# Chunk 0's field_x half loaded, half copied on the chip, and eleven f32 matmuls around its first layer

**Profiler page.** How to read it: one execution, slowest core, us unless ns; L and a number is a source line. 1 busy time by engine, 2 the same in 40 slices (tenths; PEclk the granted TensorE clock), 3 DMA queues, 4 the chain that set the end, 5 groups by cost and what they waited for, 6 DMA issues and landing times.

```text
span 639.5 us, 6292 instructions
## 1 busy us (share of the span) xinstructions
PE 598.6 (94%) x1990; PEld 368.2 (58%) x1990; DVE 546.4 (85%) x526; ACT 329.2 (51%) x382; POOL 493.7 (77%) x307
## 2 busy tenths in 40 slices
PE   0177899999999999999999999999999999999998
PEld 0034556665666666665756666666656666666453
DVE  2246899999999999999999999999999999999530
ACT  4133555556556545555555566455555555554213
POOL 6765789998989898888989898888889884656230
PEclk9988899999999999999999999999999999999899
DMA  6589997989899899789797979788997969902000
GB/s 233 131 232 254 246 253 181 231 196 256 205 245 211 244 233 290 178 234 204 203 230 191 232 193 239 171 226 171 267 195 199 240 167 225 207 8 71 0 1 0
DMA packets 59881, 122.97 MB, mean 192 GB/s; under 512 B 40024, under 2 KB 43096, under 8 KB 47597
## 3 DMA queue, kind: packets, MB, share of 16 engines
q1 hardware_dynamic: 53748, 117.67, 73.0%
q0 software_dynamic: 5120, 1.29, 1.9%
q10 hardware_dynamic: 980, 3.63, 1.6%
HBM read 120.58 MB, written 1.97 MB: 192 GB/s over the span
## 4 chain that ended last, share of the span: by engine, by line
PE 86%; DMA 5%; SPq 3%; POOL 2%; issue 1%; ACT 1%; DVE 1%; ACTq 0%
PE acc L697 81%; DMA pair_x<-x_scratch 4%; PE acc L725 3%; POOL looked_up L312 1%; SPq L399 1%; PE zp L779 1%; SPq L363 1%; ACT z_hi L510 1%; DVE z L612 1%; PE spare L739 1%; DVE whole L612 0%; PE x_psum L739 0%; PE acc L739 0%; PE hidden L739 0%; DMA bases_sb<-in_bases 0%
## 5 line engine op out<-in xcount | busy, mean ns | idle before, releaser
L323 POOL TENSOR_TENSOR z_lo<-z,z_hi 128x1024 fp32r<-128x1024 f32 x142 | 339.9, 2395 | 84.5 <-ACT z_hi L510 82.1
L697 PE MATMUL acc<-whole,w_whole 128*128 128x512 f32 (+1 forms) x542 | 254.3, 604 | 0.0
L510 ACT ACTIVATE z_hi<-z 128x1024 fp32r<-128x1024 f32 x142 | 150.4, 1059 | 189.3 <-DVE z L612 152.0
L312 POOL DMA_INDIRECT looked_up<-in_table,rows_all x160 | 153.1, 957 | 33.0 <-issue 25.4
L697 PE MATMUL acc<-z_hi,w_hi 128*128 128x512 f32 (+1 forms) x442 | 170.5, 467 | 2.4 <-ACT z_hi L510 2.4
L612 DVE TENSOR_TENSOR whole<-field_x,hidden 128x1024 f32<-128x1024 f32 x144 | 163.7, 1155 | 10.3 <-ACT hidden L488 5.6
L697 PEld LDWEIGHTS acc<-whole,w_whole 128*128 128x128 f32 (+1 forms) x542 | 102.6, 192 | 106.5 <-issue 100.2
L697 PE MATMUL acc<-z_lo,w_hi 128*128 128x512 f32 (+1 forms) x442 | 139.7, 397 | 4.3 <-DVE z_lo L621 4.1
L697 PE MATMUL acc<-z_hi,w_lo 128*128 128x512 f32 (+1 forms) x442 | 138.2, 394 | 0.0
L612 DVE TENSOR_TENSOR z<-field_x,hidden 128x1024 f32<-128x1024 f32 x112 | 135.9, 1214 | 0.0
L697 PEld LDWEIGHTS acc<-z_hi,w_hi 128*128 128x128 f32 (+1 forms) x442 | 84.0, 190 | 53.0 <-issue 34.4
(11 more groups left out here) (46 smaller groups left out, 143.4 us busy)
## 6 DMA issues: line engine op xcount, KB each, us to landing
field_x<-x_scratch SPq DMA_DIRECT2D x80, 512.0 KB, 10.0
field_x<-x_scratch SPq DMA_DIRECT2D x160, 256.0 KB, 11.9
pair_x<-x_scratch SPq DMA_DIRECT2D x15, 1170.0 KB
pair_x<-x_scratch SPq DMA_DIRECT2D x17, 468.0 KB
pair_x<-x_scratch SPq DMA_DIRECT2D x16, 234.0 KB
field_x<-in_w ACTq DMA_DIRECT2D x2, 1280.0 KB, 9.3
looked_up<-in_table,rows_all POOLq DMA_INDIRECT x160, 8.2
x_scratch<-looked_up SPq DMA_DIRECT2D x32, 40.0 KB, 11.7
```

The costliest lines, as they stand in the source:

```text
L312: pool.indirect_dma_start(looked_up[0:n, u, j], None, table, bass.IndirectOffsetOnAxis(ap=rows_all[0:n, at:at + 1], axis=0),).then_inc((ga ...
L323: nc.gpsimd.tensor_tensor(z_lo[at, LO.slot(s.c, unit), 0:unit.n], z[at, Z.slot(s.c, unit), 0:unit.n], z_hi[at, HI.slot(s.c, unit), 0:unit. ...
L510: nc.scalar.activation(z_hi[at, slot, 0:unit.n], src, ACT.Copy).then_inc(hi_ready, 1)
L697: done = nc.tensor.matmul(dst, w[at, k], v[at, k], start=start and k == 0, stop=stop and k == unit.n - 1)
```

**Old kernel.**

| what | value |
|---|---|
| time, median of 3 runs | 637.13 us (636.8 to 637.63) |
| the profiled execution | 641.3 us, span 639.5 us |
| TensorE (PE) busy | 598.6 us, 94% of the span |
| VectorE (DVE) busy | 546.4 us, 85% |
| GpSimd (POOL) busy | 493.7 us, 77% |
| ScalarE (ACT) busy | 329.2 us, 51% |
| steady stretch, 100 to 600 us | PE busy 500.00 of 500 us, granted clock 1.00, DMA share 0.81 |
| 16 to 24 us | PE 0, DMA share 0.32, 48 GB/s |
| 32 to 40 us | PE busy 6.15 of 8 us, granted clock 1.00, DMA share 0.88, 242 GB/s |
| 40 to 48 us | PE busy 6.24 of 8 us, granted clock 0.79, DMA share 0.90, 224 GB/s |
| 48 to 56 us | PE busy 5.56 of 8 us, granted clock 0.79, DMA share 1.02, 262 GB/s |
| 64 to 80 us | PE busy 13.60 of 16 us, granted clock 0.89, DMA share 0.91, 245 GB/s |

**Computes.**

```python
e = jnp.stack([tbl_0[ids[:, 0]], tbl_1[ids[:, 1]], ..., tbl_38[ids[:, 38]]], axis=1)   # 512 x 39 x 16
h = x
for i, (W, b) in enumerate(zip(Ws, bs)):
    z = jnp.einsum('bfd,bgd->bfgd', x, h)
    cur = jax.nn.relu(jnp.einsum('bfgd,fgl->bld', z, Wr) + b[None, :, None])   # l: 128 channels
    if i != n - 1:
        h, direct = cur[:, :64], cur[:, 64:]
    else:
        direct = cur
    outs.append(direct)
z = jnp.concatenate(outs, axis=1).sum(-1)
h = jnp.maximum(jnp.concatenate([z, dense_ctx], axis=1) @ W_top1 + b_top1, 0.0)
h = jnp.maximum(h @ W_top2 + b_top2, 0.0)
y = h @ W_top3
```

**Change tried.** Of chunk 0's field_x, partitions 0 to 31 (LOW) and 32 to 63 (HIGH) are loaded, in five parts of four tiles each; partitions 96 to 127 and 64 to 95 are copied from them, eight of the ten copies by ScalarE and two by VectorE. The loads of LOW parts 0, 1 and 2 stand ahead of chunk 0's pair_x in the queue, the others behind it, and the stores of chunk 1 are split in two and stand among them. TensorE runs eight f32 matmuls of already converted weights into an unused PSUM bank ahead of chunk 0's layer 0, and three behind it. The diff, cut to its core:

```diff
--- before.py
+++ after.py
@@ -118,10 +118,20 @@
         return self.done(c, u) - self.slots
-FIRST_PARTS = 2
 PART = 2
 FIELD_PARTS = len(LAYER[1]) // PART
 assert FIELD_PARTS * PART * UNIT == TILES
+LOW, HIGH = (0, 96, 0), (32, 64, 1 + HALF)
+FIRST_COPIES = {"ACT": ((LOW, 0), (LOW, 1), (LOW, 2), (HIGH, 1), (LOW, 3), (HIGH, 3), (LOW, 4), (HIGH, 4)),
+                "DVE": ((HIGH, 0), (HIGH, 2))}
+IDLE = (8, 3)
+ACT_COPIES = (1, 2, 1, 1)
+ACT_COPIES_BEHIND = (2, 3, 4)
 WHOLE = Ring("N", WHOLE_SLOTS)
 Z = Ring("S", Z_SLOTS)
@@ -249,6 +259,10 @@
         pair_x_loaded = [sem("pair_x_part0_loaded"), sem("pair_x_part1_loaded")]
         first_rest_loaded = sem("first_rest_of_pair_x_loaded")
         field_x_loaded = [[sem(f"field_x{u}_part{g}_loaded") for g in range(FIELD_PARTS)] for u in range(2)]
+        first_loaded = {(block, part): sem(f"field_x0_of_chunk0_rows{block[0]}_part{part}_loaded")
+                        for block in (LOW, HIGH) for part in range(FIELD_PARTS)}
+        first_copied_act = sem("first_copied_act")
+        first_copied_dve = sem("first_copied_dve")
         w_staged = [sem(f"w{layer}_staged") for layer in range(3)]
         w0_folded = sem("w0_folded")
         first_z_ready = sem("first_z_ready")
@@ -283,6 +297,7 @@
         TOP_LOADS = 7
         STORE_INC = 5 * 16
+        EARLY_INC = 3 * 16
         PAIR_X_INC = 16
         FIELD_X_INC = len(BLOCKS) * 16
@@ -296,6 +311,11 @@
             if c == 0:
                 return first_z_ready, len(LAYER[0])
             return made(STEPS[c - 1], LAYER[0][-1])
+        def first_block(block, part, at):
+            t0 = part * PART * UNIT
+            return field_x[at:at + 32, 0, t0:t0 + PART * UNIT]
         block = ctx.enter_context(nc.Block())
...
+            def store_early(c):   # store_x(c) up to the gathers 0 to 4, three stores (EARLY_INC)
...
+            def store_late(c):    # the gathers 5 to 9, two stores
...
@@ -398,6 +423,13 @@
                     dst = field_x[first:end, u, t0:t0 + n]
                     sp.dma_start(dst.rearrange("p t c -> p (t c)"), src).then_inc(field_x_loaded[u][part], 16)
+            def load_first(of, part):
+                dst = first_block(of, part, of[0])
+                src = bass.AP(x_dram.tensor, (of[2] + part * PART * UNIT) * COLS,
+                              [[0, 32], [1, PART * UNIT * COLS]])
+                sp.dma_start(dst.rearrange("p t c -> p (t c)"), src).then_inc(first_loaded[of, part], 16)
             def load_top():
                 for dst, src in ((wt1_sb, wt1[0:2 * P].rearrange("(k p) n -> p k n", p=P)),
@@ -406,16 +438,26 @@
                                  (wt3_sb[:], wt3), (bt1_sb[:], bt1), (bt2_sb[:], bt2)):
                     sp.dma_start(dst, src).then_inc(top_loaded, 16)
-            store_x(0)
+            store_early(0)
+            sp.wait_ge(x_stored[0], EARLY_INC)
+            load_first(LOW, 0)
+            store_late(0)
+            load_first(LOW, 1)
+            load_first(LOW, 2)
             sp.wait_ge(x_stored[0], STORE_INC)
             for part in range(2):
                 load_pair_x(0, part)
-            sp.wait_ge(first_rest_loaded, PAIR_X_INC)
-            for part in range(FIELD_PARTS):
-                load_field_x(0, 0, part)
-                if part == FIRST_PARTS - 1:
-                    store_x(1)
+            store_early(1)
+            sp.wait_ge(pair_x_loaded[1], PAIR_X_INC)
+            load_first(HIGH, 0)
+            load_first(HIGH, 1)
+            store_late(1)
+            load_first(HIGH, 2)
+            for part in range(3, FIELD_PARTS):
+                load_first(LOW, part)
+                load_first(HIGH, part)
             sp.wait_ge(x_stored[1], STORE_INC)
@@ -541,13 +583,28 @@
                     act.wait_ge(summed2, s.c)
                 relu(direct2[:], acc_of(2, s)[:], cin_b_sb[:, 2:3]).then_inc(drained[2], 1)
+            copies = iter(FIRST_COPIES["ACT"])
+            def first_copy(n):
+                for _ in range(n):
+                    of, part = next(copies)
+                    act.wait_ge(first_loaded[of, part], 16)
+                    nc.scalar.activation(first_block(of, part, of[1]), first_block(of, part, of[0]), ACT.Copy
+                                         ).then_inc(first_copied_act, 1)
+            first_copy(ACT_COPIES[0])
             x_to_psum(0)
+            first_copy(ACT_COPIES[1])
+            first_copy(ACT_COPIES[2])
             act.wait_ge(first_z_used, 1)
             finish_layer0(0, first_acc)
+            first_copy(ACT_COPIES[3])
             for s in STEPS:
                 for i, unit in enumerate(s.units()):
                     high_part(s, unit)
+                    if s.c == 0 and i in ACT_COPIES_BEHIND:
+                        first_copy(1)
                     if i == X_TO_PSUM and s.more:
                         x_to_psum(s.c + 1)
                     if i == DRAIN[2] and s.c >= 1:
@@ -636,6 +693,13 @@
                 dve.wait_ge(drained[2], c + 1)
                 sum_components(1, c, direct2[:], summed2)
+            def wait_first(part):
+                for copied, by in ((first_copied_act, "ACT"), (first_copied_dve, "DVE")):
+                    made = [k for k, (_, p) in enumerate(FIRST_COPIES[by]) if p == part]
+                    if made:
+                        dve.wait_ge(copied, made[-1] + 1)
             def products(s, units):
                 assert all(v.kind != "D" for i, u in enumerate(units) if u.kind == "D"
@@ -662,7 +726,11 @@
                         dve.wait_ge(hidden_ready[1], s.c + 1)
                     part, within = divmod(unit.t0 // UNIT, PART)
                     if unit.layer == 1 and within == 0:
-                        dve.wait_ge(field_x_loaded[s.u][part], (s.turn + 1) * FIELD_X_INC)
+                        if s.c == 0:
+                            wait_first(part)
+                        else:
+                            dve.wait_ge(field_x_loaded[s.u][part], (s.turn + s.u) * FIELD_X_INC)
                     product(s, unit)
                     if i >= SUB_LAG and units[i - SUB_LAG].kind == "D":
                         low_part(s, units[i - SUB_LAG])
@@ -679,6 +747,11 @@
                 tiles = slice(unit.t0, unit.t0 + unit.n)
                 h = x_psum[0:ROWS0].unsqueeze(1).to_broadcast([ROWS0, unit.n, COLS])
                 nc.vector.tensor_tensor(first_z[:, tiles], pair_x[:, tiles], h, ALU.mult).then_inc(first_z_ready, 1)
+            for of, part in FIRST_COPIES["DVE"]:
+                dve.wait_ge(first_loaded[of, part], 16)
+                nc.vector.tensor_copy(first_block(of, part, of[1]), first_block(of, part, of[0])
+                                      ).then_inc(first_copied_dve, 1)
             for s in STEPS:
                 products(s, s.units())
@@ -724,13 +797,23 @@
                 pe.wait_ge(half_ready, s.c + 1)
                 nc.tensor.matmul(acc_of(2, s)[:], w_half[:], half[:], start=False, stop=True).then_inc(half_used, 1)
+            some_weights = w_whole[:, 0:COLS // (UNIT * CHANNELS)].rearrange("p k t l -> p (k t l)")
+            def idle_matmuls(n):
+                for _ in range(n):
+                    nc.tensor.matmul(spare[:], w_whole[:, 0, 0], some_weights, start=True, stop=True)
             pe.wait_ge(w0_folded, 1)
+            pe.wait_ge(w_hi_ready, 3)
+            idle_matmuls(IDLE[0])
             for k, unit in enumerate(LAYER[0]):
                 pe.wait_ge(first_z_ready, k + 1)
                 for t in range(unit.t0, unit.t0 + unit.n):
                     done = nc.tensor.matmul(first_acc[:], staged[0][:, t], first_z[:, t],
                                             start=t == 0, stop=t == TILES0 - 1)
             done.then_inc(first_z_used, 1)
+            idle_matmuls(IDLE[1])
             pe.wait_ge(w_lo_ready, 3)
```

More of the change, by code:

```diff
@@ L354, in _, with store @@
         def _(sp):
[L355 to L367, removed]
+            def store(c, first_row, j0, j1, lanes):
+                n = lanes * CHUNK_B
+                dst = bass.AP(x_dram.tensor, (c * ROWS_X + first_row) * COLS,
+                              [[DIM, n], [LANES * COLS, j1 - j0], [1, DIM]])
+                sp.dma_start(dst, looked_up[0:n, c % 2, j0:j1, :]).then_inc(x_stored[c % 2], 16)
+            def store_early(c):
+                u = c % 2
+                sp.wait_ge(gathered_early[u], (c // 2 + 1) * 16 * WRAP_GATHERS)
+                store(c, 1, 0, WRAP_GATHERS, LANES)
+                store(c, 1 + FIELDS, 0, WRAP_GATHERS, LANES)
                 j, lane = divmod(HALF, LANES)
@@ L371, in store_x @@
                 sp.dma_start(dst, looked_up[lane * CHUNK_B:(lane + 1) * CHUNK_B, u, j, :]).then_inc(x_stored[u], 16)
-                sp.wait_ge(gathered_late[u], (turn + 1) * 16 * (GATHERS - WRAP_GATHERS))
-                store(1 + WRAP, WRAP_GATHERS, GATHERS - 1, LANES)
-                store(1 + (GATHERS - 1) * LANES, GATHERS - 1, GATHERS, LAST_LANES)
+            def store_late(c):
```

(6 more changed lines are left out.)

**After the run.** Change in run time: -0.56%.

| | before | after |
|---|---|---|
| median, 14 executions each | 637.98 us (636.75 to 641.34) | 634.72 us (633.42 to 636.86) |
| ratio, 95% interval | | 0.9944 (0.9928 to 0.9959) |
| the profiled execution | 641.3 us, span 639.5 | 633.63 us, span 631.8 |

The change makes the kernel 3.3 us faster by the medians, 0.56% by the ratio. The two profiled executions lie 7.7 us apart, more than twice as much. That alone says that a pair of profiles is no measure of this change: the one of before is the slowest of its 14, the one of after among the fastest.

A forecast was written before the change was run, and what follows sets the result against it. Before 70 us the transfers on one queue bound the kernel, from about 100 to 600 us busy TensorE. Layer 1, the start and the vanished stall give 5 + 1 + 1 = 7 us: 630.3 us, range 627.0 to 634.0.

The forecast's parts named there:

- the three terms of the sum: Gains from layer 1 of chunk 0, the start, and the stall behind layer 1: 5 + 1 + 1 = 7 us.
- that of layer 1: Chunk 0's layer 1: halving field_x's bytes shortens it by 5 us.
- that of the start: Ahead of chunk 0's layer 1: faster layer 0 worth about 2 us, some 1 us lost to later pair_x.
- The third: Behind chunk 0's layer 1: the stall and slow restart at 68.30 mostly vanish, 1 to 2 us, 1 in the sum.
- Layer 1 takes 18 to 19 us, 5 us less.: Chunk 0's layer 1, some 23.5 us before, takes 18 to 19 us with field_x's bytes halved, 5 us less.
- its strongest rival: Before 70 us: ScalarE's copies and late HIGH parts delay roundings and products, TensorE cools; ends at 639 us; slower 0.04.
- Warm matmuls make layer 0 shorter, and pair_x comes 1 us later, so 1 us is won at the start.: Chunk 0's layer 0: seven tiles nearer 0.90 than 1.27 us, about 2 us; two field_x parts ahead of pair_x cost 1.
- The stall for pair_x and the slow restart vanish, 1 to 2 us, of which 1 in the sum.: At 68.30 us: TensorE's 2.36 us stand and slow restart mostly vanish, if chunk 1's pair_x lands about 10 us sooner.
- The slow restart: TensorE after its 2.36 us stand: 0.85 us for two fp32r matmuls, against 0.45 undisturbed.
- What is brought forward arrives at the end.: TensorE is busy from about 100 to 600 us, so work brought forward at the start should arrive at the end.
- The stalls: Chunk 0's layer 1 waits 2.87 us for field_x; the next layer 0 4.68 for pair_x, then TensorE stands 2.36.

**Why the prediction was right in its direction and too large.**

The forecast was 630.3 us, some 7 us below the 637.13 us then known for the kernel before, with a range of 627.0 to 634.0; measured were 634.72 us, just outside it, a gain of 3.3 us from a median of 637.98 over 14 executions (ratio 0.9944, interval 0.9928 to 0.9959). A second session gave a ratio of 0.9922 (0.9894 to 0.9949), 5.0 us. Layer 0 and layer 1 below are those of chunk 0 where no chunk is named.

**The main cause of the gain** is the new way of loading chunk 0's field_x: half of it is loaded, and part of that ahead of pair_x; the idle matmuls have no part that can be measured. With the new loading and its copies but no idle matmuls the ratio to before was 0.9938, with the eleven idle matmuls alone 0.9992. Two terms bring it. Layer 1 no longer waits for arriving field_x: it took 23.09 and 24.22 us in two profiles of before, and 20.81 in all three profiles with the new loading and its copies. And what follows, layer 0 of chunk 1 and layer 2 of chunk 0, took 25.01 and 23.64 us before and 20.8 us after, since pair_x of chunk 1 is there before VectorE needs it: its load was issued at 47.9 and 48.8 us before and at 38.8 and 41.3 after. No run separates the halving from the new order. By size the halving is the larger part: it takes 2.6 MB out of the queue, and the three parts of rows 0 to 31 that moved ahead of pair_x, into a time when the DMA share had been 0.32, are another 0.8 MB.

**The main cause of the missing part** is the price of the copies. With all ten left out and layer 0 not held up, the kernel took 629.26 us, a ratio of 0.9842 beside 0.9922 for the whole change on the same chip: by those ratios 10.1 and 5.0 us of gain, so the copies take back about half. With only the four late ScalarE copies left out, layer 1 fell from 20.81 to 17.63 us, 3.2 us. Another 1.3 to 1.7 us lie between layer 0 and layer 1, where a copy on VectorE stands ahead of the first product (4.0 us in the mean of the two profiles of the change and 4.45 with the four left out, against 2.75 without any copy). One wait shows how the four cost their 3.2 us: a product ready at 47.93 us was rounded at 51.39, behind two copies of 1.91 us; GpSimd's z_lo and then TensorE had to follow.

Two of the three terms of the sum failed, that of layer 1 (5 us forecast, 2.9 measured) and that of the start (1 us forecast, a loss of 2.1 measured). The third was too small and hid part of it (1 us in the sum, 3.5 measured), which is luck and no merit of the forecast. Point by point:

- *Layer 1 takes 18 to 19 us, 5 us less.* This step failed. The copy was sized rightly, 2 us forecast and 1.91 measured, but not what it does in the chain: four copies stand in order ahead of and among six roundings, and layer 1 took 20.8 us, some 2.9 us less than the mean 23.7 of the two profiles of before. The forecast counted layer 1 to the end of its last matmul, 0.6 us more than these figures from start to start; so counted it took 21.4 us with the copies and 18.2 without the four late ones. The 18 to 19 us were those of a layer 1 that pays nothing for them. The prediction had named this very mechanism as its strongest rival, and left too little of it in the sum.
- *Warm matmuls make layer 0 shorter, and pair_x comes 1 us later, so 1 us is won at the start.* This step failed too: the sign was wrong. Layer 1 started at 40.90 and 40.39 us before, at 41.29 and 44.16 after. Three things are in it. First, an earlier end of layer 0 is worth little in the kernel before: with the idle matmuls alone it ended at 37.14, and the first product waited until 39.77 for field_x; in two profiles of before the product started at 39.53 and 39.02. Secondly, the last product of layer 0 was released by pair_x at 32.13, 32.53 and 33.02 us with the old order of loads (mean 32.6), and at 32.61, 36.53, 34.01, 33.37, 33.32 and 34.76 with the new one (mean 34.1), some 1.5 us later with a spread of 3.9, so the forecast's 1 us is not contradicted. About 0.9 of it is there when these loads are issued (at 21.8 us and 22.7 in the mean), behind the three loads of field_x that now stand ahead of them, not two as the sum had it. For the rest two later loads of field_x are a likely reason: the new order issues them before the last piece of pair_x has landed, the old one waited for it (in one profile they were issued at 31.48 and the piece landed at 36.5). In the five profiles that did so the piece came 10.2 to 14.0 us after its issue; in the one that issued them later, with all copies left out and layer 0 on time, after 10.8, where the old order has 10.4 to 11.0. No run moved either, so both reasons are argued and not shown. Thirdly, a copy of a late part of rows 32 to 63 on VectorE stands ahead of the first product: between the end of layer 0 and layer 1 lie 4.56, 3.52, 3.87 and 4.45 us in the profiles that make it, and 2.75 and 2.76 in those without copies. The kernel before had 2.75, 3.52 and 4.00 there, the longer ones where field_x came last; one wait took the place of another.
- *The stall for pair_x and the slow restart vanish, 1 to 2 us, of which 1 in the sum.* Right in kind and too small: the stretch shrank by 2.8 to 4.2 us (from 23.64 and 25.01 to 20.8). The slow restart was also misread: 0.85 us is the length of a record of two matmuls, 0.45 the distance of two starts; from start to start the restart took 0.65.
- *What is brought forward arrives at the end.* Right. From the start of chunk 1's layer 1 to the end of the span it took 548.4 to 549.0 us in every profile but the first of before (550.5).
- *The time of before.* The stalls were read from one profile. That execution, 641.3 us, was the slowest of 14; in a second one VectorE waited 3.9 us for pair_x, not 4.7, and TensorE stood 1.03 us behind it, not 2.36. What a profile shows of a stall is one draw.

With the means of the two profiles of each kernel the sum closes: start of layer 1 2.1 us later, layer 1 2.9 shorter, the stretch behind it 3.5 shorter, together 4.3 us, between the 3.3 and the 5.0 us of the two comparisons. The start alone differs by 2.9 us between the two profiles of the change, so its share of 2.1 us is the least certain.

The Trainium skill, in "ScalarE: Activation LUTs", section "What ACT_TABLE_LOAD costs", gives an ACTIVATE with immediate operands 186 ns and 0.833 ns for each element of a partition, an estimate of 1.89 us for 2048; this case's traces agree with 1.91. The Trainium skill, in "VectorE: DVE Perf Modes", section "The perf-mode tier table (the rule you actually need)", gives 1227 ns for an fp32 tensor_copy of 2048 elements; such a copy took 1.22 us here on VectorE in most cases (1.34 and 1.38 in two), 0.7 less than on ScalarE.

**What to carry to other kernels.**

A transfer that is replaced by copies on an engine can cost twice: in the copy's own time, and in everything behind it in that engine's program. Ask of each copy which instruction of the chain stands right behind it and whether its data come before that instruction is due; here four copies of 1.9 us in such places cost 3.2 us of TensorE's time, while the three of rows 0 to 31 that were loaded early, done at 29.2 us, stood ahead of nothing that was due. Warming TensorE pays only where TensorE is what the stretch waits for: with the idle matmuls left out the clock was 0.65 from 40 to 48 us, and layer 1 took the same 20.81 us. And for a change of half a per cent, profile each kernel twice before reading a stall's length off the trace.

**What the runs showed of the hardware.**

TensorE's clock fell while TensorE was busy. In the last step four f32 matmuls with only 16 rows run back to back (two records each). The first profile of before, windows and then TensorE's timeline:

```profile
598.00:600.00 2.00, 2.00 (x5) 0.66 (x4) 0.59 (x1) 1.25 (x2) 0.00 (x0) 1.00 0.00 0
600.00:602.00 2.00, 2.00 (x5) 0.89 (x4) 2.00 (x4) 0.73 (x2) 0.00 (x0) 0.81 0.00 0
602.00:604.00 2.00, 2.00 (x3) 0.50 (x2) 2.00 (x2) 0.87 (x1) 0.00 (x0) 0.50 0.00 0
```

```profile
598.62 1.12 PE L739 MATMUL acc<-field_x 16*128 16x512 f32 x2
...
601.35 1.91 PE L739 MATMUL spare<-field_x 16*128 16x512 f32 x2
603.19 5.24 PE L697 MATMUL acc<-whole,w_whole 128*128 128x512 f32 x6
```

TensorE is busy 2.00 of 2 us in each window, and the granted clock goes from 1.00 to 0.50, the lower of its two levels (1.2 against 2.4 GHz), towards the end of the 16-row matmuls, and stays there until 608. Four other profiles have the fall in shorter form: both of the change (0.50 from 598 to 600 in the first, from 600 to 602 in the second), that of the idle matmuls alone (0.50 from 602 to 604) and that of all copies left out with layer 0 on time (0.50 from 592 to 594). The remaining four of the nine do not have it. The stretch around it, from one matmul of the half tile to the next (583.09 to 622.09 us in the first profile of before), took 36.94 to 36.97 us in those four, 37.33 to 37.35 in the four with the short fall, and 39.00 in the first profile of before. The four 16-row matmuls had run just before the fall in each of the five, but they ran in the other four as well, so they alone do not bring it about. What makes the clock fall there in some executions and not in others stays open; no run was made on it. The Trainium skill, in "TensorE: Matmul & The Clock Gate", section "What's actually happening", says that the clock depends on how busy the engine has been recently; these windows, in which the profile counts the engine as busy throughout, differ from that.

VectorE filled 64 partitions with 10240 f32 elements each in two ways, by one memset and by five copies of 2048:

```profile
21.87 8.59 DVE L738 MEMSET field_x<- 64x10240 f32 x1 [2.19 <-issue]
```

```profile
19.41 5.78 DVE L740 COPY field_x<-field_x 64x2048 f32<-64x2048 f32 x5
```

The memset's row says 8.59 us, but ahead of it stand 2.19 us in which VectorE waited for nothing that the profile shows, so from the end of the instruction before it the fill took 10.78 us. The copies took 5.78: copying something was the quicker fill.
